# A two-layer graph network on one core: layer 1 with six slots of split pairs, filled two ahead, and its bias as three bfloat16 rows

## The chip, the core and the metric

The kernel runs on one core of a Trainium2 chip, as one program. The metric is the device time in microseconds. Five engines work side by side and wait for each other on semaphores: TensorE (PE) for matrix products, VectorE (DVE), ScalarE (ACT), GpSimd (POOL), and SyncE (SP), which here issues transfers and passes on that they have landed. DMA engines move data between HBM and the on-chip memory.

## The reference, cut to what matters

There are 6250 nodes with 512 features and 100000 edges, ordered by `dst`. `dst` is skewed: low nodes have many more edges than high ones.

```python
h = relu(layernorm(x))
x = x + layer0(h, edge_attr_8, src, dst, W, b, w_att_src, w_att_dst)   # attention over edges
h = relu(layernorm(x))
# layer 1:
neigh = segment_sum(h[src], dst) / max(deg, 1)[:, None]
y = h @ W_self.T + neigh @ W_neigh.T + bias
y = layernorm(y) * gamma + beta
x = x + y
```

## The kernel before

Edges are taken in order, 128 at a time, and two such groups make a pair; there are 392 pairs. Nodes are taken in 49 tiles of 128. A tile d owns the pairs `lo` to `hi` that hold its edges; the last pair of a tile is the first of the next. `bounds` reads both from a table at run time. Tile 0 has some 56 pairs after its first, tiles beyond 32 have 4 or 5.

**Layer 1, the sums over edges.** POOL gathers the rows `h[src]` of a pair from HBM with two indirect DMAs (L656) into one of 8 places of `g_ring`. It needs the pair's indices in `idx_ring` (staged by ACT, L728) and a free place, freed when DVE has subtracted (semaphore `lo1`). SP turns landings into the semaphore `in1`, in order (L571 to L574). ACT copies the pair to `hi_r` in fp32r (`split`, L825 to L829), which rounds it, and DVE writes `lo_r = g_ring - hi_r` (`new_pair1`, L1673). PE then adds `one_hot.T @ hi_r` and `one_hot.T @ lo_r` into the tile's bank for each half of the pair (`add1`, L1093). The one-hot matrices are made by DVE (`hot_rest`, L1610), with one buffer for each half. `hi_r` and `lo_r` have 3 slots (`WORK`), and ACT and DVE work one pair ahead of the one-hots.

**Order by hand.** Each engine runs the tiles in a written order. PE in tile d (`tile1`, L1144): the first pair; the own term of tile d-2 (`own1`: the bias product L1128 and four products L1130); the second pair; half of the neighbour products (L1139); the third pair; the other half; the transposes of tile d-1; the rest of the pairs. ACT does its tile work (`between1`, L869: `hT` and `mT` copies, square root, means, loads and stores) and then `new_pair1` for pairs one ahead, each of which waits by `slot_free` until the first pair of the tile and pair u-2 are done on PE. DVE makes the second pair's one-hots, then its tile work (`between1`, L1692), then one-hots and subtraction in turn.

**The bias** is added by a product of one row of ones and `row_bias`, both fp32 (L1128). Layer 1's weights and rows are loaded by SP after it has passed on all landings of layer 0 (L565 to L570), into `scan`, which is last read at the start of layer 0's sums, when PE transposes the coefficients (L1049). PE waits for them at L1091.

Of the kernel before, what the change touches and what calls it, by code (L numbers as in the profile page):

```python
# [13 lines left out]
F32 = mybir.dt.float32  # L14
# [10 lines left out]
P = 128  # L25
# [20 lines left out]
RING = 8  # L46
WEIGHED, WORK = 5, 3
ACT_HEADS = 4
AHEAD = 2
GW = 2 * DIM  # L50
# [22 lines left out]
def gnn_kernel(nc, x, src, dst, dist, w0t, b0, att_src, att_dst, wst, wnt, bias, gamma, beta, out):  # L73
# [17 lines left out]
    with ctx:  # L91
        def sb(name, shape, dt=F32):
            return ctx.enter_context(nc.sbuf_tensor(name, shape, dt))
# [17 lines left out]

        src_e = sb("src_e", [P, TILES + 2 * (RING + 1)], I32)
        src_g = sb("src_g", [P, TILES], I32)
# [55 lines left out]
        with nc.sbuf_tensor("msg", [P, WEIGHED * GW], F32) as msg:  # L169
            pass  # L170
        hi_r = sb("hi_r", [P, WORK * GW], F32R)
        lo_r = sb("lo_r", [P, WORK * GW], F32R)
        mT = [sb(f"mT{k}", [P, DIM]) for k in range(2)]
# [5 lines left out]

        below = hn[0][0:64, 0:PAIRS]  # L180
        src_c = ex_buf[0:ROWS, 0:ROW_EDGES].bitcast(I32)
        dst_c = ex_buf[0:ROWS, ROW_EDGES:2 * ROW_EDGES].bitcast(I32)
# [36 lines left out]
        row_bias, row_gamma, row_beta = (scan[:, (2 * KC + q) * DIM:(2 * KC + q + 1) * DIM] for q in range(3))  # L219
        ones_r = cont[:, :]  # L220
        ex3 = ex_buf[:, :].rearrange("p (t h) -> p t h", h=EW)
# [180 lines left out]

        def slot_free(eng, firsts, u, done_f, done_b):

            wait(eng, done_f, firsts)
            wait(eng, done_b, u)

        def load_row(eng, row, of, signal):
# [4 lines left out]
        def _(sp):  # L413
# [144 lines left out]

            with sp.Fori(0, PAIRS // RING) as i:
                for k in range(RING):  # L560
                    sp.wait_ge(g_in[k], 32 * (i + 1))
                    sp.sem_inc(in0, 1)  # L562
            sp.sem_inc(in0, AHEAD - 1)

            sp.dma_start(ws.rearrange("p (k n) -> p k n", k=KC),  # L565
# [5 lines left out]
            with sp.Fori(0, PAIRS // RING) as i:  # L571
                for k in range(RING):
                    sp.wait_ge(g_in[k], 32 * (i + 1) + 32 * (PAIRS // RING))
                    sp.sem_inc(in1, 1)  # L574


# [99 lines left out]
        def _(act):  # L676
# [148 lines left out]
            def split(u):  # L825

                act.wait_ge(in1, u + 1)
                act.activation(ring(hi_r, u, WORK, GW), ring(g_ring, u, RING, GW), ACT.Copy).then_inc(hi1, 1)  # L828
                stage(u + RING, idx1)  # L829

            def new_pair1(d, u):
                slot_free(act, d + 1, u, done_f1, done_b1)
                split(u)
# [51 lines left out]
            def tile1(d, k):  # L885
                lo, hi = bounds(act, d)
                between1(d, k, lo)
                rest_of(act, lo, hi, lambda u: new_pair1(d, u + 1))

            load_h1(0, 0)  # L890
            load_h1(1, 1)
            for u in range(2):
                split(u)
# [10 lines left out]
        def _(pe):  # L904
# [182 lines left out]

            pe.wait_ge(m_one, 1)
            pe.sem_inc(done_a1, 1)
# [3 lines left out]
            def add1(k, one_hot, u, t, start):  # L1093
                for part in (hi_r, lo_r):
                    last = mm(ps[k][:, :], one_hot[:, :], part[:, bass.ds((u % WORK) * GW + t * DIM, DIM)],  # L1095
                              start=start and part is hi_r, stop=True, skip_group_check=True)
                return last
# [26 lines left out]
            def own1(d, k):  # L1124

                pe.wait_ge(m_hT, d + 1)
                wait(pe, n_yn, d - 1)
                mm(ps[6 + k][:, :], ones_r, row_bias[0:1, :], start=True, stop=False)  # L1128
                for c in range(KC):
                    last = mm(ps[6 + k][:, :], hT[k][:, c * P:(c + 1) * P], ws[:, c * DIM:(c + 1) * DIM],  # L1130
                              start=False, stop=False)
                last.then_inc(m_self, 1)
# [50 lines left out]
        def _(dve):  # L1183
# [489 lines left out]
            def new_pair1(u):  # L1673

                dve.wait_ge(hi1, u + 1)
                tt(ring(lo_r, u, WORK, GW), ring(g_ring, u, RING, GW), ring(hi_r, u, WORK, GW).bitcast(F32),  # L1676
                   ALU.subtract).then_inc(lo1, 1)
# [22 lines left out]
            def tile1(d, k):  # L1700
                lo, hi = bounds(dve, d)

                def hots(u):
                    hot_rest(u, k, ohr_rest, hot_a1, hot_b1, done_a1, done_b1)

                def body(u):
                    hots(u)
                    new_pair1(u + 1)
                def between():
                    between1(d, k)  # L1710
                    if in_tiles(d + 1):
# [36 lines left out]
```

## Time and profile before

| | us |
|---|---|
| runs shown | 3302.5, 3316.0, 3320.0 |
| median | 3315.97 |
| the profiled execution | 3318.13 |
| its span, first to last instruction | 3316.3 |

| engine | busy us | share of the span |
|---|---|---|
| PE, products | 2734.7 | 82% |
| POOL | 2308.8 | 70% |
| DVE | 2160.7 | 65% |
| ACT | 1319.3 | 40% |

All times are in microseconds from the span's start unless marked ns. Layer 0's sums run from about 885 to 1968, layer 1's from 1978 to the end. "Busy" leaves out register, branch and semaphore instructions. A wait is put down to the event that came last by the profile. PEclk is the clock that PE was granted, 1.00 being 2.4 GHz and 0.50 1.2 GHz. The ends of PE's products are modelled, so starts are the better measure.

### The profile page before, as it was taken

To read this page: it belongs to the slowest core of one execution; us is meant where nothing else is said; L and a number is where in the kernel's file an instruction comes from. 1 tells how busy PE (TensorE), PEld (TensorE's weight loads), DVE (VectorE), ACT (ScalarE), POOL (GpSimd) and SP (SyncE) were. 2 spreads that over 40 slices of the span, in tenths; PEclk is the share of its full clock that TensorE was granted. 3 is DMA by queue.
4 is the path that set the end of the run, shared out by engine and by line. 5 is a ranking of instruction groups with operands and counts; after the bars stand their busy time and mean duration, and the time that the engine had idled before them with its cause. 6 is when DMAs were issued, how large, how long until landed. Compare 5 with 4: busy or idle time off the path is not lost.

```text
span 3316.3 us, 69830 instructions
## 1 busy us (share of the span) xinstructions
PE 2734.7 (82%) x11615; PEld 1538.8 (46%) x11616; DVE 2160.7 (65%) x4390; ACT 1319.3 (40%) x3738; POOL 2308.8 (70%) x2074
## 2 busy tenths in 40 slices
PE   6887999871499999999999966677788888888997
PEld 2434776550255555555555433334444444444443
DVE  7786665454766666666666765556667777666665
ACT  2330000001345555555666653334444454444443
POOL 3556777775477777777777648887878877766561
PEclk9997998775699999999999985557788999989898
DMA  4553443320367777777777766566666677656552
GB/s 116 136 148 91 118 120 95 77 47 6 111 197 203 214 216 221 229 230 233 239 240 231 228 217 172 170 172 180 187 203 200 201 213 218 201 177 191 165 176 90
DMA packets 237136, 570.23 MB, mean 172 GB/s; under 512 B 69163, under 2 KB 69164, under 8 KB 236970
## 3 DMA queue, kind: packets, MB, share of 16 engines
q0 software_dynamic: 137984, 412.77, 44.4%
q10 hardware_dynamic: 65538, 132.16, 12.1%
q1 hardware_dynamic: 33576, 24.88, 2.7%
q8 instruction: 12, 0.20, 0.0%
q14 instruction: 26, 0.21, 0.0%
HBM read 515.71 MB, written 52.54 MB: 171 GB/s over the span
## 4 chain that ended last, share of the span: by engine, by line
PE 40%; issue 19%; POOL 13%; DVE 11%; DMA 9%; DVEq 3%; ACT 2%; ACTq 1%; POOLq 0%; SPq 0%
PE bank L1095 11%; PE bank L1059 11%; POOL es_r L637 9%; PE bank L1130 7%; DMA g_ring<-h_tab,idx_ring 6%; PE bank L1139 5%; POOL g_ring L656 4%; PE bank L1128 2%; PE bank L958 2%; DVE st L1204 1%; PE bank L1061 1%; DMA xt<-x 1%; DVE lo_r L1676 1%; DVE ohr_rest L1445 1%; DVE hn L1628 1%
## 5 line engine op out<-in xcount | busy, mean ns | idle before, releaser
L656 POOL DMA_INDIRECT g_ring<-h_tab,idx_ring x1568 | 1771.7, 1130 | 672.2 <-issue 406.1
L1059 PE MATMUL bank<-msg,oh_rest 128*128 x1560 | 855.2, 637 | 69.8 <-DVE oh_rest L1445 53.8
L828 ACT ACTIVATE hi_r<-g_ring (+1 forms) x392 | 414.3, 1058 | 624.7 <-PE bank L1095 325.9
L1676 DVE TENSOR_TENSOR lo_r<-g_ring,hi_r (+1 forms) x392 | 480.2, 1225 | 199.4 <-ACT hi_r L828 180.6
L1095 PE MATMUL bank<-hi_r,ohr_rest 128*128 x780 | 424.5, 544 | 188.2 <-DVE ohr_rest L1445 187.9
L751 ACT ACTIVATE msg<-g_ring,coef (+1 forms) x1572 | 418.2, 336 | 284.4 <-SPq L562 164.8
L637 POOL DMA_INDIRECT es_r<-es_tab,st_i x392 | 408.1, 1041 | 131.1 <-issue 128.1
L1061 PEld LDWEIGHTS bank<-ex_buf,oh_rest 128*128 128x128 f32 x1560 | 296.4, 190 | 373.2 <-issue 373.2
L1599 DVE TENSOR_TENSOR msg<-g_ring,coef (+1 forms) x393 | 377.6, 961 | 134.6 <-SPq L562 84.9
L1445 DVE TENSOR_SCALAR oh_rest<-iod,dst_e 128x128 f32<-128x128 f32 x780 | 237.9, 314 | 213.1 <-PE bank L1061 180.6
L1445 DVE TENSOR_SCALAR ohr_rest<-iod,dst_e 128x128 fp32r<-128x128 f32 x780 | 213.6, 296 | 238.5 <-PE bank L1095 216.3
L1095 PE MATMUL bank<-lo_r,ohr_rest 128*128 x780 | 352.1, 451 | 0.0
L1095 PEld LDWEIGHTS bank<-hi_r,ohr_rest 128*128 128x128 f32 x780 | 169.5, 217 | 367.0 <-issue 345.4
L1007 PE MATMUL bank<-es,g_ring 128*128 128x200 bf16 x2352 | 302.0, 271 | 0.0
L1059 PEld LDWEIGHTS bank<-msg,oh_rest 128*128 128x128 f32 x1560 | 235.1, 190 | 85.9 <-issue 85.1
L1130 PE MATMUL bank<-scan,hT 128*128 128x512 f32 x392 | 230.7, 743 | 0.0
L1061 PE MATMUL bank<-ex_buf,oh_rest 128*128 x1560 | 222.6, 215 | 0.0
L723 ACT COPY ex_buf<-edf 128x512 f32<-128x512 f32 (+1 forms) x13 | 8.2, 633 | 535.8 <-DVE edf L1518 535.8
L1007 PEld LDWEIGHTS bank<-es,g_ring 128*128 128x128 bf16 x2352 | 197.7, 104 | 47.5 <-issue 11.8
L728 ACT COPY idx_ring<-src_e (+1 forms) x800 | 145.6, 184 | 137.9 <-DVE scan L1533 49.1
L1095 PEld LDWEIGHTS bank<-lo_r,ohr_rest 128*128 128x128 f32 x780 | 174.6, 224 | 43.9 <-issue 22.5
L958 PE MATMUL bank<-g_ring,hT 128*128 128x512 f32 x392 | 183.7, 614 | 0.0
(187 smaller groups left out, 2820.1 us busy)
## 6 DMA issues: line engine op xcount, KB each, us to landing
ex_buf<-node_tab ACTq DMA_DIRECT2D x49, 512.0 KB
g_ring<-h_tab,idx_ring POOLq DMA_INDIRECT x1568, 3.8
xt<-x ACTq DMA_DIRECT2D x94, 256.0 KB, 3.7
h_tab<-ho SPq DMA_DIRECT2D x49, 256.0 KB, 2.9
ex_buf<-low_rows ACTq DMA_DIRECT2D x49, 256.0 KB
x_tab<-hn ACTq DMA_DIRECT2D x49, 256.0 KB, 4.2
h_tab<-ho ACTq DMA_DIRECT2D x49, 256.0 KB
ho<-h_tab ACTq DMA_DIRECT2D x49, 256.0 KB, 4.2
```

Source lines behind the costliest of these rows:

```text
L637: pool.indirect_dma_start(es_r[k][:, c * HEADS:(c + 1) * HEADS], None, es_tab, bass.IndirectOffsetOnAxis(ap=st_i[k][:, c:c + 1], axis=0)). ...
L656: pool.indirect_dma_start(g_ring[:, k * GW + t * DIM:k * GW + (t + 1) * DIM], None, table, bass.IndirectOffsetOnAxis(ap=idx_ring[:, 2 * m ...
L751: last = act.activation(msg[:, bass.ds((u % WEIGHED) * GW + col, HEAD_DIM)], g_ring[:, bass.ds((u % RING) * GW + col, HEAD_DIM)], ACT.Copy ...
L828: act.activation(ring(hi_r, u, WORK, GW), ring(g_ring, u, RING, GW), ACT.Copy).then_inc(hi1, 1)
L1007: last = mm(o, ohv[k][q][:, edges], es3[:, (3 * q + m) * SPREAD:(3 * q + m + 1) * SPREAD], start=False, stop=(q == 1 and m == 2), skip_gro ...
L1059: mm(ps[k][:, :], one_hot[:, :], msg[:, bass.ds((u % WEIGHED) * GW + t * DIM, DIM)], start=start, stop=True, skip_group_check=True)
L1061: return mm(ps[2 + k][:, 0:EW], one_hot[:, :], ex_buf[:, bass.ds((2 * u + t) * EW, EW)], start=start, stop=True, skip_group_check=True)
L1095: last = mm(ps[k][:, :], one_hot[:, :], part[:, bass.ds((u % WORK) * GW + t * DIM, DIM)], start=start and part is hi_r, stop=True, skip_gr ...
L1130: last = mm(ps[6 + k][:, :], hT[k][:, c * P:(c + 1) * P], ws[:, c * DIM:(c + 1) * DIM], start=False, stop=False)
L1445: return ts(o, iod[k][:, :], dst_e[:, bass.ds(2 * u + t, 1)], None, ALU.is_equal)
L1599: tt(msg[:, bass.ds((u % WEIGHED) * GW, heads * HEAD_DIM)].rearrange("p (a e) -> p a e", e=HEAD_DIM), g_ring[:, bass.ds((u % RING) * GW, h ...
L1676: tt(ring(lo_r, u, WORK, GW), ring(g_ring, u, RING, GW), ring(hi_r, u, WORK, GW).bitcast(F32), ALU.subtract).then_inc(lo1, 1)
```

## The change

- `hi_r` and `lo_r` have six slots (`SPLIT`) and lie in `ex_buf` and `coef`, which layer 0 has done with. Their old place keeps its size as `past_msg`.
- ACT and DVE work two pairs ahead (`EARLY`). ACT's split of a pair waits only for a count of PE's steps; `slot_free` goes. Three pairs are split before the first one-hots, and the index table has two more columns.
- SP loads the weights and the three rows of layer 1 as soon as the coefficients have been transposed, ahead of passing on layer 0's landings.
- The bias is split by DVE into three bfloat16 rows at partitions 0, 32 and 64 of a zeroed tile of 96 rows; ones stand in the same rows of `ones_b`. The bias product is one bfloat16 product over 96 rows.

```diff
-WEIGHED, WORK = 5, 3
+WEIGHED, WORK, SPLIT = 5, 3, 6
-AHEAD = 2
+AHEAD, EARLY = 2, 2
-        hi_r = sb("hi_r", [P, WORK * GW], F32R)
-        lo_r = sb("lo_r", [P, WORK * GW], F32R)
+        past_msg = sb("past_msg", [P, 2 * WORK * GW])
+        hi_r = ex_buf[:, 0:SPLIT * GW].bitcast(F32R)
+        lo_r = coef[:, 0:SPLIT * GW].bitcast(F32R)
-        ones_r = cont[:, :]
+        spare = 2 * KC * DIM + 3 * DIM
+        bias_b = scan[0:96, spare:spare + DIM // 2].bitcast(BF16)
+        ones_b = scan[0:96, spare + DIM // 2:spare + DIM // 2 + P // 2].bitcast(BF16)
...
# SP, ahead of passing on in0
+            sp.wait_ge(t_bt, -(-TPC // 4))
             sp.dma_start(ws...), sp.dma_start(wn...), three load_row   (moved here)
...
# SP, at the end
+            sp.sem_inc(in1, EARLY - 1)
...
# ACT
             def new_pair1(d, u):
-                slot_free(act, d + 1, u, done_f1, done_b1)
+                act.wait_ge(done_b1, u - SPLIT + 1 + WORK)
                 split(u)
-                rest_of(act, lo, hi, lambda u: new_pair1(d, u + 1))
+                rest_of(act, lo, hi, lambda u: new_pair1(d, u + EARLY))
-            for u in range(2):
+            for u in range(EARLY + 1):
                 split(u)
...
# PE
-            pe.wait_ge(m_one, 1)
+            pe.wait_ge(m_one, 14)
-                mm(ps[6 + k][:, :], ones_r, row_bias[0:1, :], start=True, stop=False)
+                mm(ps[6 + k][:, :], ones_b, bias_b, start=True, stop=False)
...
# DVE
                 def body(u):
                     hots(u)
-                    new_pair1(u + 1)
+                    new_pair1(u + EARLY)
-                second_then_rest(dve, lo, hi, hots, between, body, after=lambda u: new_pair1(u + 1))
-            dve.memset(ones_r, 1.0).then_inc(m_one, 1)
-            for u in range(2):
+                second_then_rest(dve, lo, hi, hots, between, body, after=lambda u: new_pair1(u + EARLY))
+            dve.wait_ge(s_w1, 80)
+            dve.memset(bias_b, 0.0).then_inc(m_one, 1)
+            dve.memset(ones_b, 0.0).then_inc(m_one, 1)
+            dve.wait_ge(m_one, 2)
+            for m in range(3):
+                copy(part_b, rest_f if m else row_bias[:, :]).then_inc(m_one, 1)
+                dve.wait_ge(m_one, 4 * m + 3)
+                tt(rest_f, rest_f if m else row_bias[:, :], part_b, ALU.subtract).then_inc(m_one, 1)
+                copy(bias_b[32 * m:32 * m + 1, :], part_b[32 * m:32 * m + 1, :]).then_inc(m_one, 1)
+                dve.memset(ones_b[32 * m:32 * m + 1, :], 1.0).then_inc(m_one, 1)
+                dve.wait_ge(m_one, 4 * m + 6)
+            for u in range(EARLY + 1):
                 new_pair1(u)
```

## Rows read from the trace of the kernel before

**Rows 1.** The page: the span.

```profile
span 3316.3 us, 69830 instructions
```

**Rows 2.** Table of stretches: length, PE, PEld, DVE, ACT, POOL busy (instructions), PEclk, DMA, GB/s.

```profile
2150.00:2200.00 50.00, 33.48 (x78) 19.62 (x76) 27.01 (x52) 18.90 (x33) 40.24 (x33) 0.57 0.60 168
2700.00:2750.00 50.00, 43.64 (x149) 24.46 (x148) 36.74 (x72) 24.39 (x43) 39.94 (x34) 1.00 0.69 203
2850.00:2900.00 50.00, 45.40 (x128) 23.54 (x129) 33.20 (x69) 20.87 (x38) 35.63 (x31) 0.90 0.66 203
```

**Rows 3.** Waits from 2000 to 2230: in total, times, longest.

```profile
ACT hi_r L828 <- SPq L574: 143.5, 74, 2.4
```

**Rows 4.** Waits from 2860 to 3260.

```profile
ACT hi_r L828 <- PE bank L1095: 147.8, 56, 7.3
...
POOL g_ring L656 <- DVE lo_r L1676: 95.2, 31, 5.7
```

**Rows 5.** Chain of waits: pieces (start, us, what), and its shares from 2800 to 3303.

```profile
2708.14 4.29 DMA g_ring<-h_tab,idx_ring
...
2715.54 1.19 PE bank L1095 x4
...
2717.78 3.63 PE bank L1130 x8
...
2809.50 1.20 PE bank L1095 x4
...
2871.76 2.00 PE bank L1128 x2
2891.43 1.05 PE bank L1128 x2
...
2911.85 6.68 PE bank L1130 x8
...
by line: PE bank L1095 29.3%; PE bank L1130 26.4%; PE bank L1139 19.5%; issue 7.2%; PE bank L1128 7.1%; DVE lo_r L1676 3.2%; PE bank L1116 2.4%; PE bank L1121 2.3%; DVE ohr_rest L1445 1.3%; DVEq L1676 0.7%; DVEq L1445 0.4%; DVE st L1204 0.1
```

**Rows 6.** Order of time in tile 0: start, us, instruction, idle before and its end.

```profile
2193.64 1.23 DVE L1676 TENSOR_TENSOR lo_r<-g_ring,hi_r  x1 [1.49 <-ACT hi_r L828]
2194.14 1.55 POOL L656 DMA_INDIRECT g_ring<-h_tab,idx_ring  x1 [0.30 <-issue]
2195.99 0.95 POOL L656 DMA_INDIRECT g_ring<-h_tab,idx_ring  x1 [0.30 <-issue]
```

**Rows 7.** Order of time on PE at the start of tile 27.

```profile
2888.36 0.50 PE L1095 MATMUL bank<-hi_r,ohr_rest 128*128 x1 [0.79 <-DVE ohr_rest L1445]
...
2890.57 0.39 PE L1095 MATMUL bank<-lo_r,ohr_first 128*128 x1
2890.80 0.40 PE L1095 MATMUL bank<-hi_r,ohr_first 128*128 x1
```

**Rows 8.** Groups by line: count, busy, mean ns, idle before; L1128 from 2800 to 3303.

```profile
L1128 PE MATMUL bank<-scan,cont 1*128 1x512 f32 x56 | 37.8, 759 | 0.2 <-ACT hT L839 0.2
...
L1388 DVE CAST ed<-ed_n 128x392 bf16<-128x392 f32 x1 | 0.5, 541 | 0.0
...
L1628 DVE TENSOR_TENSOR hn<-hn,xt 128x512 f32<-128x512 f32 x49 | 33.0, 673 | 0.0
...
L656 POOL DMA_INDIRECT g_ring<-h_tab,idx_ring x1568: 943/949/1992, 865.8 to 3252.1; - x196
```

**Rows 9.** Order of time between the layers.

```profile
1978.54 0.95 POOL L656 DMA_INDIRECT g_ring<-h_tab,idx_ring  x1 [30.87 <-DMA h_tab<-ho]
...
1984.51 1.23 DVE L1676 TENSOR_TENSOR lo_r<-g_ring,hi_r 128x1024 fp32r<-128x1024 f32 x1 [9.60 <-ACT hi_r L828]
...
1989.59 0.79 PE L1095 MATMUL bank<-hi_r,ohr_first 128*128 x1 [21.87 <-DVE ohr_first L1445]
```

**Rows 10.** Order of time at layer 0's start, and SP's last issue.

```profile
878.53 0.33 PE L1049 MATMUL bank<-ident,scan 128*128 128x128 f32 x1 [0.54 <-DVE ex_buf L1585]
...
881.36 2.75 DVE L1599 TENSOR_TENSOR msg<-g_ring,coef 128x768 f32<-128x768 f32 x3
...
1954.62 0.44 SPq L409 DMA_DIRECT2D scan<-beta  x1
```

More of the change, by code:

```diff
@@ L110, in gnn_kernel @@
         row_ad = sb("row_ad", [P, DIM])
-        src_e = sb("src_e", [P, TILES + 2 * (RING + 1)], I32)
+        src_e = sb("src_e", [P, TILES + 2 * (RING + EARLY)], I32)
         src_g = sb("src_g", [P, TILES], I32)
@@ L401, in tile_done @@
             eng.wait_ge(done_b, lo + WORK)
-        def slot_free(eng, firsts, u, done_f, done_b):
-            wait(eng, done_f, firsts)
-            wait(eng, done_b, u)
         def load_row(eng, row, of, signal):
@@ L556, in _ @@
             move(TPC - 1, 0, TPC // 2)
[L559 to L563, printed above, removed]
+            sp.wait_ge(t_bt, -(-TPC // 4))
             sp.dma_start(ws.rearrange("p (k n) -> p k n", k=KC),
@@ L572, in _ @@
                 for k in range(RING):
+                    sp.wait_ge(g_in[k], 32 * (i + 1))
+                    sp.sem_inc(in0, 1)
+            sp.sem_inc(in0, AHEAD - 1)
+            with sp.Fori(0, PAIRS // RING) as i:
+                for k in range(RING):
                     sp.wait_ge(g_in[k], 32 * (i + 1) + 32 * (PAIRS // RING))
                     sp.sem_inc(in1, 1)
+            sp.sem_inc(in1, EARLY - 1)
         @block.gpsimd
@@ L827, in split @@
                 act.wait_ge(in1, u + 1)
-                act.activation(ring(hi_r, u, WORK, GW), ring(g_ring, u, RING, GW), ACT.Copy).then_inc(hi1, 1)
+                act.activation(ring(hi_r, u, SPLIT, GW), ring(g_ring, u, RING, GW), ACT.Copy).then_inc(hi1, 1)
                 stage(u + RING, idx1)
             def new_pair1(d, u):
-                slot_free(act, d + 1, u, done_f1, done_b1)
+                act.wait_ge(done_b1, u - SPLIT + 1 + WORK)
                 split(u)
@@ L1094, in add1 @@
                 for part in (hi_r, lo_r):
-                    last = mm(ps[k][:, :], one_hot[:, :], part[:, bass.ds((u % WORK) * GW + t * DIM, DIM)],
+                    last = mm(ps[k][:, :], one_hot[:, :], part[:, bass.ds((u % SPLIT) * GW + t * DIM, DIM)],
                               start=start and part is hi_r, stop=True, skip_group_check=True)
@@ L1675, in new_pair1 @@
                 dve.wait_ge(hi1, u + 1)
-                tt(ring(lo_r, u, WORK, GW), ring(g_ring, u, RING, GW), ring(hi_r, u, WORK, GW).bitcast(F32),
+                tt(ring(lo_r, u, SPLIT, GW), ring(g_ring, u, RING, GW), ring(hi_r, u, SPLIT, GW).bitcast(F32),
                    ALU.subtract).then_inc(lo1, 1)
@@ L1715, in between @@
                         hot_first(1, d + 1, hi, 1 - k, ohr_first, hot_f1, done_f1)
-                second_then_rest(dve, lo, hi, hots, between, body, after=lambda u: new_pair1(u + 1))
-            dve.memset(ones_r, 1.0).then_inc(m_one, 1)
-            for u in range(2):
+                second_then_rest(dve, lo, hi, hots, between, body, after=lambda u: new_pair1(u + EARLY))
+            part_b, rest_f = ex_buf[:, 6 * GW:6 * GW + DIM // 2].bitcast(BF16), ex_buf[:, 6 * GW + DIM // 2:6 * GW + DIM // 2 + DIM]
+            dve.wait_ge(s_w1, 80)
[10 more added lines that the diff above has]
+            for u in range(EARLY + 1):
                 new_pair1(u)
```

## The prediction

> **What bounds the kernel now.** I read layer 1 in four steps: where GpSimd (POOL) is full, who waits in each stretch, the chain of waits, and then single tiles in order of time. Layer 1 begins at about 1978 us and ends with the span at 3316.3 us [rows 1].
>
> The table of 50 us stretches shows two regimes [rows 2]. At 2150 and at 2700 us POOL is busy for 40 of 50 us with 33 or 34 gathers. Each gather is followed by a gap of 0.30 us in which it waits for nothing, so 34 of them make 10 us more: POOL has no idle time. From 2850 to 2900 it makes 31, and TensorE (PE) is busy for 45.4 of 50 us. The waits agree: from 2000 to 2230 ACT's split waits 143.5 us for SP, that is for landed gathers, [rows 3]. From 2860 to 3260 POOL waits 95.2 us for `lo_r` to free ring places and ACT's split waits 147.8 us for PE [rows 4]. So the first regime runs at the rate of the gathers and the second at the rate of PE. The border is in the chain: its last piece of gather landing begins at 2708.14 us, in tile 17, and then it goes by PE's products to the end [rows 5]. Tile 18 starts at 2715.5. PE's time for a tile is now above POOL's. After that some waits of ACT are still put down to SP, but they have the lengths (1.50, 2.38 us) of its waits for PE, while POOL gains on PE there. I read them as waits for PE's slots with SP's signal as the last event.
>
> Why the gathers take so long is seen in the first tile [rows 6]. Gathers take 0.95 and 1.55 us by turns, with 0.30 us gaps: 3.08 to 3.1 us a pair. The longer one (2194.14) started during DVE's `lo_r` subtraction (2193.64 to 2194.87) and ended 0.82 us after it. Later 34 gathers in 50 us give 2.94 us a pair [rows 2].
>
> **The change part by part.**
>
> *Bias row in bfloat16.* Today L1128 multiplies one fp32 row by `row_bias`, in two records, once a tile. In a tile at the full granted clock (1.00, the 2.4 GHz level) it takes 1.05 us of the chain (2891.43), in one at the half level 2.00 us (2871.76) [rows 5]. The chain from 2800 to 3303 gives L1128 7.1% of 503 us, 35.7 us, for 28 products of two records each [rows 5, 8]: 1.28 us each. The new product has one pass over 512 columns with 96 rows. Its price isn't in the trace. Bounds: nothing, and half of today's (one of two equal passes, 0.52 us at full clock). The nearest row in columns is an fp32r product of 512 columns, whose starts lie 0.23 us apart (2890.57 to 2890.80) [rows 7], so I take 0.23. That is 22% of 1.05, leaves 7.8 of 35.7 us and saves **27.9 us** (17.9 to 35.7). DVE keeps up: in these tiles it waits for PE before the one-hots of the third pair, by 0.5 us or more, and PE asks for them only after a further dense product, so an earlier product moves everything behind it.
>
> The five tiles 18 to 22 run from 2715.5 to 2809.5 [rows 5], 18.8 us each, with 6 pairs each, of which POOL needs 17.6 us. They may each give 0.82 us, 4.1 in all, and the gathers allow 5.7. I take **3.5** (0 to 4.1). Before tile 18 the same saving lies under the gathers and gives nothing.
>
> *Six slots, two ahead.* The split now waits only for the pair 5 back, and DVE subtracts one pair further ahead. This adds no instruction per pair. What it frees is ACT's wait for PE (147.8 us) and POOL's for `lo_r` (95.2 us) [rows 4], but in the second regime neither is on the path: when PE wants a pair it has been split, and PE's own gaps at a tile's end (0.79 us at 2888.36) wait for the one-hots of DVE, which come behind a 1.23 us subtraction in DVE's order [rows 6, 7]. DVE has as many of both as before. In the first regime POOL has no idle time to give. There the deeper lookahead costs once: DVE's program puts `lo_r` of pair u+2 ahead of the one-hots of u+1, so PE runs a pair further behind the landing. ACT too does the split of the second pair ahead before the copies for PE's dense work, and these queue behind it. At the border PE then has one pair more to do: between nothing and one landing period, 3.08 us; I take **+2.5**. Three splits ahead of the first one-hot also shift PE's first product by a pair (1989.6 to some 1992.6), inside that same lag.
>
> *Bias conversion on DVE.* Two memsets, then three rounds of cast, subtraction, one-row copy and memset: 14 instructions. From rows: cast of 392 columns 0.54 us, so some 0.6 to 0.7 for 512; subtraction of 512 columns 0.67 [rows 8]; a one-row copy no more than a cast, a memset some 0.2 (both estimates). With their waits 7 us, between 5 and 8. They stand where DVE idles for the 9.60 us before 1984.51, until the first split [rows 9]: hidden. Without that cover they would cost 7 us. They run while POOL issues its first gathers (1978.54 on) and can hold up one or two by the 0.6 us seen at 2194: I take **+0.5** (0 to 1.2). PE's wait for 14 instead of 1 has behind it only the first product, which needs the gathers anyway.
>
> The Trainium skill ("SBUF — State Buffer", Who interferes with whom) says that a DVE instruction with two SBUF inputs contends with a GpSimd instruction that reads SBUF, and that casts in a two-port mode take the shared ports. The stretched gather at 2194.14 agrees for the first; by the second the casts too would hold up gathers, which leaves the sum in the same half microsecond.
>
> *Weights loaded in layer 0.* SP now waits for the last transposes of the coefficients, issues five transfers, and only then forwards landings. Past SP's forwarding of `in0` are moved: 2 weight loads and 3 rows; five issues like the one at 1954.62 (0.44 us) take some 2.5 us [rows 10]. The last transpose group lies at 878.5 and the first weighing at 881.36 [rows 10], so the forwarding is late by some 0.5 us: **+0.5** (0 to 2.5). The 2.75 MB then share the DMA engines with gathers while the first 8 pairs are already issued, a lead that PE has to use up first. At the old place nobody waited: the last issue was at 1954.62 and PE's first product at 1989.6, behind stored tiles and gathers [rows 9, 10]. Moving it gives nothing.
>
> **Sum.** −27.9 −3.5 +2.5 +0.5 +0.5 = −27.9 us. The profiled execution took 3318.1 us (span 3316.3), so 3290.2. The median of the runs shown is 3316.0, 2.1 us lower: **3288**.
>
> **Rivals.**
>
> *A. The clock stays up.* In 16 of 28 own-term products after 2800 us (L1130) the clock is at the half level for part, 5.1 to 6.7 us in the chain (6.68 at 2911.85) instead of 3.63 (2717.78) [rows 5]. Their excess sums to 31 us. It falls where PE has gaps at a tile's end. If fewer short products or another order kept it up, 3288 − 31 = 3257. For it: a one-row product disappears. Against: in tile 26 PE's clock had fallen at 2870, before L1128 began at 2871.76. Chance 0.13.
>
> *B. The clock falls in more tiles.* The same gaps now stand in a shorter tile. If the other 12 own-term products fell too, at 2.5 us each, +30: 3318, no change. For it: gaps of 0.79 us stand in fast tiles too [rows 7]. Chance 0.10. The Trainium skill ("TensorE: Matmul & The Clock Gate", A second HAM failure mode) says that small idle spots between groups of products can make the clock swing; with it every tile would be such a tile. The trace shows both kinds.
>
> *C. Slower: the gathers.* 238 pairs (tiles 0 to 17) pass at the gathers' rate. If the new order puts `lo_r` in a worse place against them, a gather takes longer: rows show 1.55 us for one that met it, and 1.99 at most [rows 6, 8]. A quarter microsecond more per pair is 238 × 0.25 = 59 us: 3347. It decides from 0.19 us a pair (45 us). For it: the measured 0.6 us per meeting. Against: in the steady state landing, split and subtraction follow each other as before, whatever pair they serve. Chance 0.08.
>
> *D. The saving is hidden.* If something beside the product sets the second regime (ACT's copies of `hT`, DVE's tile work), only some 5 us come: 3311. Against: before this product PE waited only 0.2 us for `hT` in all [rows 8]. Chance 0.07.
>
> A deep gain from the slots (the 95 us of POOL) I leave inside A's edge, as PE is 90% busy there.
>
> **How the numbers follow.** The forecast has 0.62 and its own range is 3270 to 3303: the bounds of the product (8 to 10 us each way), of the lag and issue terms (3 us), and some clock falls of 2.8 us more or fewer. With A down to 3256 and D up to 3312, 0.82 is covered. No change means within 0.5%, 16.6 us, about what a measurement of this kernel can tell: faster is under 3299.4. Faster: 0.56 of the forecast and A, 0.69. Same: the forecast's slow edge 0.06, B and D, 0.23. Slower: C, 0.08.
>
> **What would show it.** Right: the bias product has one record a tile of 0.2 to 0.5 us; the stretch 2000 to 2700 still has 33 to 34 gathers in 50 us; tiles with 5 pairs at full clock take 16.7 instead of 17.5 us; DVE's casts end before the first split; PE's first product comes 3 us later. Wrong: gather counts that differ by one or more in 50 us (C), a granted clock from 2850 on that differs from 0.91 by over 0.03 (A, B), or a wait of the bias product (D).

## The result, and the profile of the changed kernel

The changed kernel takes 3249.39 us (median of 4 runs, 3246.19 to 3253.32), the kernel before beside it 3314.51 us (4 runs): ratio 0.984, 95% interval 0.9804 to 0.9876. By the medians that is 65 us faster where 28 were forecast, and the new median lies below the range, which began at 3256. The ratio and its interval are worth 53 us (41 to 65): the four runs of the kernel before lie high, as its medians beside the experiments are 3301 to 3312 us. Ratios and intervals, unlike the medians, leave out two slow runs: one of `e4_wide_fp32`, 4209.08 us at a granted clock of 0.55 and not explained, and one of the kernel before beside e9 to e11, 3321.97 us at 0.882. The profiled execution has a span of 3245.5 us instead of 3316.3 [rows 1].

Here are the stretches of the changed kernel that answer to [rows 2], with the columns as there.

```profile
2150.00:2200.00 50.00, 33.58 (x76) 19.82 (x76) 27.30 (x53) 18.91 (x33) 40.25 (x33) 0.57 0.61 169
2700.00:2750.00 50.00, 41.48 (x142) 23.28 (x140) 37.81 (x78) 26.37 (x47) 39.94 (x34) 1.00 0.71 216
2850.00:2900.00 50.00, 43.81 (x147) 24.95 (x146) 37.17 (x76) 24.94 (x46) 39.95 (x34) 0.97 0.74 222
2850.00:3200.00 350.00, 310.93 (x1050) 176.90 (x1049) 263.27 (x530) 173.84 (x317) 249.46 (x206) 0.99 0.67 205
```

The last of these stretches in the kernel before:

```profile
2850.00:3200.00 350.00, 315.57 (x926) 165.69 (x926) 229.88 (x459) 151.94 (x275) 218.49 (x185) 0.91 0.59 181
```

At 2150 nothing has moved: POOL is full with 33 gathers. From 2850 to 3200 PE is busy for about as long as before (311 against 316 us) but gets through 1050 products by the trace's count instead of 926, and POOL through 206 gathers instead of 185. The granted clock is 0.99 instead of 0.91. An estimate from this: L1128 takes 1.05 us at full clock and 2.00 at the half level, about double, so where PE sets the pace a stretch of length L at a mean clock c loses about (1 − c) × L, 9% of it before and 1% now.

The chain of waits of the changed kernel (start, us, what), from 2850 to 2960, and its shares from 2790 to 3232:

```profile
2857.93 3.43 PE bank L1130 x8
...
2873.95 3.44 PE bank L1130 x8
...
2891.25 4.36 PE bank L1130 x8
```

```profile
by line: PE bank L1095 31.4%; PE bank L1130 21.8%; PE bank L1139 21.0%; issue 8.7%; DVE coef L1676 3.9%; PE bank L1116 2.6%; PE bank L1121 2.5%; DMA g_ring<-h_tab,idx_ring 1.8%; PE bank L1128 1.7%; DVE ohr_rest L1445 1.5%; DVEq L1676 0.8%; 
```

Against [rows 5]: the bias product L1128 falls from 7.1% to 1.7% of the chain. The own-term products L1130, after 2800 mostly 5.1 to 6.7 us before, are now 3.4 us in nearly every tile. In the whole chain from tile 23 on, three of them are above 4.2 us, against 16 before.

The waits of the changed kernel from 2860 to 3260 (total, times, longest), which answer to [rows 4]; POOL's wait for DVE has left the head of the list:

```profile
ACT sd L851 <- DVE mv L1207: 109.7, 23, 5.3
...
POOL g_ring L656 <- issue: 52.6, 163, 2.1
...
ACT ex_buf L828 <- PE bank L1095: 35.3, 30, 2.7
```

The order of time between the layers (the changed kernel names `hi_r` as `ex_buf` and `lo_r` as `coef`), and at the start of layer 0; they answer to [rows 9, 10]:

```profile
1973.26 0.27 DVE L1720 MEMSET scan<- 96x256 uint32 x1
...
1977.03 1.02 POOL L656 DMA_INDIRECT g_ring<-h_tab,idx_ring  x1 [31.46 <-DMA h_tab<-ho]
...
1978.25 0.17 DVE L1728 MEMSET scan<- 1x128 bf16 x1
...
1983.18 1.23 DVE L1676 TENSOR_TENSOR coef<-g_ring,ex_buf 128x1024 fp32r<-128x1024 f32 x1 [4.77 <-ACT ex_buf L828]
...
1991.33 0.79 PE L1095 MATMUL bank<-ex_buf,ohr_first 128*128 x1 [25.12 <-DVE ohr_first L1445]
```

```profile
878.20 0.49 SPq L407 DMA_DIRECT2D scan<-beta  x1
...
879.02 2.69 DVE L1599 TENSOR_TENSOR msg<-g_ring,coef 128x768 f32<-128x768 f32 x3 [1.41 <-SPq L567]
```

The conversion of the bias runs from 1973.26 to 1978.42 and DVE is still idle for 4.77 us behind it. PE starts 14.30 us after the first gather instead of 11.05. In layer 0 the first weighing waits 1.41 us for SP.

To see where the 70.8 us of the span went, I took the start of each tile's first product from the order of time on PE. Length in us of the stretches between tile starts:

| kernel | tiles 0-2 | 3-17 | 18-22 | 23-47 |
|---|---|---|---|---|
| before | 296.9 | 429.0 | 94.0 | 463.0 |
| after | 296.9 | 420.9 | 91.4 | 404.0 |
| after, another execution (`e9_after_again`) | 293.4 | 431.9 | 93.3 | 400.8 |

The start of the sums costs 1.7, tiles 3 to 17 give 8.1, tiles 18 to 22 give 2.6, tiles 23 to 47 give 59.0, and the rest after the last tile's start gives 2.9. The 8.1 can't be told from the spread: two executions of the changed kernel differ by 11 there, and the second takes longer there than the kernel before. Of the other 62.7 us, 59.0 lie in tiles 23 to 47. A tile of 5 pairs without a fall of the clock takes 16.53 instead of 17.50 us, which makes 24 us in 25 tiles. The other 35 I put down to half-clock time. Of the six tiles that took over 20 us (23, 24, 26, 28, 30 and 36), tiles 26 and 30 now take 16, tile 36 takes 17.7, and tiles 23, 24 and 28 still 19.2 to 20.2. All this is one execution of each kernel, and that of the kernel before is a long one (3318 us).

### The profile page after: what moved, and what is told of

It reads as the page before. It is cut to its first block, busy times and chain, and to the rows that moved or that the text cites. A ratio compares the mean times of both kernels' runs of the same rounds, so it can differ in the third digit from the quotient of the medians.

```text
span 3245.5 us, 69748 instructions
## 1 busy us (share of the span) xinstructions
PE 2647.2 (82%) x11566; PEld 1522.8 (47%) x11567; DVE 2157.2 (66%) x4404; ACT 1319.7 (41%) x3740; POOL 2304.0 (71%) x2074
## 4 chain that ended last, share of the span: by engine, by line
PE 29%; issue 21%; DMA 15%; POOL 15%; DVE 10%; ACT 4%; DVEq 3%; ACTq 2%; SPq 1%; POOLq 0%
DMA g_ring<-h_tab,idx_ring 11%; POOL es_r L637 9%; PE bank L1059 8%; PE bank L1095 8%; POOL g_ring L656 6%; PE bank L1130 4%; PE bank L1139 4%; PE bank L958 2%; DMA xt<-x 2%; DMA es_r<-es_tab,st_i 1%; DVE st L1204 1%; DMA st_i<-src_g 1%; DVE coef L1676 1%; PE bank L1061 1%; ACT ex_buf L828 1%
## 5 line engine op out<-in xcount | busy, mean ns | idle before, releaser
L1676 DVE TENSOR_TENSOR coef<-g_ring,ex_buf (+1 forms) x393 | 481.4, 1225 | 239.7 <-ACT ex_buf L828 219.5
L828 ACT ACTIVATE ex_buf<-g_ring (+1 forms) x393 | 415.0, 1057 | 489.2 <-SPq L573 442.4
L1095 PE MATMUL bank<-ex_buf,ohr_rest 128*128 x780 | 432.9, 555 | 207.5 <-DVE ohr_rest L1445 207.5
L1095 PE MATMUL bank<-coef,ohr_rest 128*128 x780 | 360.6, 462 | 0.0
L1095 PEld LDWEIGHTS bank<-ex_buf,ohr_rest 128*128 128x128 f32 x780 | 174.2, 223 | 389.7 <-issue 366.6
L1095 PEld LDWEIGHTS bank<-coef,ohr_rest 128*128 128x128 f32 x780 | 180.3, 231 | 44.5 <-issue 20.5
L1130 PE MATMUL bank<-scan,hT 128*128 128x512 f32 x392 | 184.6, 615 | 0.0
L1139 PE MATMUL bank<-scan,mT 128*128 128x512 f32 x392 | 183.7, 592 | 0.0
```

The lines of the kernel that those rows point to most:

```text
L828: act.activation(ring(hi_r, u, SPLIT, GW), ring(g_ring, u, RING, GW), ACT.Copy).then_inc(hi1, 1)
L1095: last = mm(ps[k][:, :], one_hot[:, :], part[:, bass.ds((u % SPLIT) * GW + t * DIM, DIM)], start=start and part is hi_r, stop=True, skip_g ...
L1676: tt(ring(lo_r, u, SPLIT, GW), ring(g_ring, u, RING, GW), ring(hi_r, u, SPLIT, GW).bitcast(F32), ALU.subtract).then_inc(lo1, 1)
```

## The experiments

What had to be told apart: whether the part that I had not counted comes from the bias product's length, from what kind of product it is, from the slots and the order, or from the moved weights. Later runs ask what then holds the tiles and the first regime. All ratios are against the kernel before on the same chip, whose medians there were 3302.0 us (runs e1 to e4), 3301.2 (e5 to e8), 3305.4 (e9 to e11) and 3312.2 (e12).

### The parts alone

**`e1_bias_only`**: the kernel before with the bias part alone.

```diff
-                mm(ps[6 + k][:, :], ones_r, row_bias[0:1, :], start=True, stop=False)
+                mm(ps[6 + k][:, :], ones_b, bias_b, start=True, stop=False)
...
# and DVE's conversion of the bias, as in the changed kernel
```

> The kernel before with the bias product alone changed to one bfloat16 product over 96 rows (three slots, one ahead, weights at the old place). Theory P (the one-row fp32 product is what brings the clock down in half of the tiles): the granted clock from 2850 us on is 0.97 or more, own-term products of over 4.5 us become 3 or fewer of the last 26, and the time falls by 50 to 60 us against before. Theory S (the new clock comes from the slots and the lookahead): the clock stays near 0.91, some 13 to 16 own-term products stay above 4.5 us, and the time falls by some 25 to 30 us, the price of the product alone.

Measured: 3245.07 us, ratio 0.9846 (0.978 to 0.9911).

**`e2_slots_only`**: six slots and two ahead, with the old bias product and the weights at their old place.

```diff
-WEIGHED, WORK = 5, 3
+WEIGHED, WORK, SPLIT = 5, 3, 6
-AHEAD = 2
+AHEAD, EARLY = 2, 2
...
-                slot_free(act, d + 1, u, done_f1, done_b1)
+                act.wait_ge(done_b1, u - SPLIT + 1 + WORK)
```

> The kernel after with the old one-row fp32 bias product and the weights loaded at the old place: six slots and two ahead alone. Theory P: the clock from 2850 us on stays near 0.91 and the time changes by 0 to -12 us (the tiles up to 22 came 10.6 us earlier in the changed kernel). Theory S: the clock rises to 0.97 and the time falls by 35 to 45 us. The prediction's own step (a lag of one pair) would give +1 to +3 us.

Measured: 3310.76 us, ratio 1.0037 (1.0007 to 1.0067).

**`e3_late_weights`**: the changed kernel with the weights and rows loaded at the old place.

```diff
-            sp.wait_ge(t_bt, -(-TPC // 4))
+            with sp.Fori(0, PAIRS // RING) as i:
+                for k in range(RING):
+                    sp.wait_ge(g_in[k], 32 * (i + 1))
+                    sp.sem_inc(in0, 1)
+            sp.sem_inc(in0, AHEAD - 1)
...
# the two weight loads and three rows stand behind this, as in the kernel before
```

> The kernel after with the weights loaded at the old place, the end of layer 0. Both theories: within 4 us of the kernel after, as nobody waited for the weights there. If the early load had a part in the gain (fewer transfers at the border of the layers), it is slower than after by more, and PE's first product of layer 1 comes later against layer 0's last.

Measured: 3244.82 us, ratio 0.9817 (0.9744 to 0.989).

**`e7_six_slots_one_ahead`**: the changed kernel with one pair of lookahead.

```diff
-AHEAD, EARLY = 2, 2
+AHEAD, EARLY = 2, 1
...
-            sp.sem_inc(in1, EARLY - 1)
```

> The kernel after with the lookahead back at one pair and the six slots kept. If the prediction's lag step is right (two ahead costs once, at most one landing period), PE's first product of layer 1 comes some 3 us earlier against the first gather and the time is 0 to 3 us under after. If two ahead feeds PE better at the tiles' borders, it is slower than after by 3 us or more, and PE's waits for the subtraction grow.

Measured: 3246.03 us, ratio 0.9824 (0.9787 to 0.9862).

The table of stretches from 2850 to 3200, first e1, then e2 (PEclk is the column after POOL):

```profile
2850.00:3200.00 350.00, 310.18 (x1050) 176.19 (x1050) 263.76 (x529) 175.38 (x319) 253.92 (x208) 0.99 0.68 207
```

```profile
2850.00:3200.00 350.00, 315.11 (x934) 166.45 (x933) 231.22 (x462) 151.24 (x278) 215.97 (x184) 0.91 0.59 181
```

The bias part alone is the whole gain, clock included: with it 1050 products at 0.99, without it 934 at 0.91. The slots alone give nothing; their interval leaves a loss of 2 to 22 us, where 0 to 12 us of gain were expected with the clock at 0.91. In the profiled execution of e2 tiles 23 to 47 take 450.2 us against 463.0, at the same clock of 0.91, so some 13 us of such a stretch can be the difference between two executions. Neither the lookahead nor the place of the weights, taken back from the changed kernel, makes a difference that these runs can tell from none. In e2 ACT's waits for PE fall from 133.7 us in the same stretch of the kernel before, POOL's for DVE stay at its 80.6, and the end doesn't move (waits of e2 from 2860 to 3200):

```profile
POOL g_ring L654 <- DVE coef L1674: 80.2, 26, 5.8
ACT ex_buf L826 <- PE bank L1093: 77.2, 27, 7.1
```

### Length or kind of the product

**`e4_wide_fp32`**: the kernel before with an fp32 bias product of the old one's columns and passes, over 96 rows of which 95 are zero.

```diff
-                mm(ps[6 + k][:, :], ones_r, row_bias[0:1, :], start=True, stop=False)
+                mm(ps[6 + k][:, :], ones_f, bias_f, start=True, stop=False)
...
+            dve.memset(bias_f, 0.0).then_inc(m_one, 1)
+            dve.memset(ones_f, 0.0).then_inc(m_one, 1)
+            dve.wait_ge(m_one, 2)
+            copy(bias_f[0:1, :], row_bias[0:1, :]).then_inc(m_one, 1)
+            dve.memset(ones_f[0:1, :], 1.0).then_inc(m_one, 1)
```

> The kernel before with its fp32 bias product made over 96 rows, 95 of them zero, so that it takes the same two records and the same 1.05 us at full clock but uses 96 rows of the array. Theory P in the form that the rows count: the clock from 2850 us on is 0.97 or more and the time falls by 25 to 35 us at an unchanged length of the product. In the form that only the length of the tile and the phase count: as before, within 8 us, clock near 0.91. Theory S: as before.

Measured: 3263.84 us, ratio 0.9878 (0.9792 to 0.9964). The time falls by 38 us by the medians, by 12 to 69 by the interval.

**`e5_one_row_bf16`**: the changed kernel with a bf16 product over one row; the other two parts of the bias are left out.

```diff
-                mm(ps[6 + k][:, :], ones_b, bias_b, start=True, stop=False)
+                mm(ps[6 + k][:, :], ones_b[0:1, :], bias_b[0:1, :], start=True, stop=False)
```

> The kernel after with the bfloat16 bias product over one row instead of 96; the second and third parts of the bias are left out of the sum. Theory P1 (any one-row product brings the clock down): several of the last 26 own-term products take over 4.5 us, clock from 2850 us on 0.93 or less, slower than after by 15 us or more. Theory P2 (it is the time spent in a one-row product that counts, 1.05 us before and 0.22 us here): clock 0.97 or more, within 5 us of after.

Measured: 3255.92 us, ratio 0.9866 (0.9813 to 0.9919). That is 6.5 us above the changed kernel's median, where at most 5 were expected, with the clock up as expected.

**`e6_no_bias`**: the kernel before without the bias product; the bias is left out of its result.

```diff
-                mm(ps[6 + k][:, :], ones_r, row_bias[0:1, :], start=True, stop=False)
                 for c in range(KC):
-                              start=False, stop=False)
+                              start=(c == 0), stop=False)
```

> The kernel before without any bias product; the bias is left out of the result. It measures the new product by its absence: with the clock up (both theories of P), the 25 tiles from 23 to 47 take 0.22 us a tile less than in the bias-only kernel, 400.3 - 5.5 = 395 us, and the time is 5 to 9 us under it. If the shorter tile made the clock fall by its gaps (the prediction's rival B), the clock from 2850 on would be under 0.95 here.

Measured: 3233.4 us, ratio 0.9795 (0.9751 to 0.984).

**`e8_double_one_row`**: the kernel before with a second one-row fp32 product, of a row of zeros.

```diff
                 mm(ps[6 + k][:, :], ones_r, row_bias[0:1, :], start=True, stop=False)
+                mm(ps[6 + k][:, :], ones_r, ex_buf[0:1, 6 * GW:6 * GW + DIM], start=False, stop=False)
...
+            dve.memset(ex_buf[0:1, 6 * GW:6 * GW + DIM], 0.0).then_inc(m_one, 1)
```

> The kernel before with a second one-row fp32 product in each tile, of a zero row, which adds nothing to the sum: the suspected cost doubled. Its own length is 1.05 us at full clock, 28 us over the PE-bound tiles. Theory P: the clock falls in more tiles too (over 17 of the last 26 own-term products above 4.5 us, clock from 2850 on 0.88 or less), so 40 to 65 us slower than before. If only the length mattered: 25 to 33 us slower at clock 0.91.

Measured: 3382.45 us, ratio 1.0241 (1.0203 to 1.028). The sizes expected under theory P missed: the loss is 81 us and not 40 to 65, the clock from 2850 on is 0.89 and not 0.88 or less, and 16 of the last 26 own-term groups are above 4.5 us, not over 17 (14 in the kernel before).

| kernel | bias product | tiles 23-47 | PEclk 2850 to 3200 |
|---|---|---|---|
| before | fp32, 1 row | 463.0 | 0.91 |
| `e8_double_one_row` | fp32, 1 row, twice | 492.7 | 0.89 |
| `e2_slots_only` | fp32, 1 row | 450.2 | 0.91 |
| `e4_wide_fp32` | fp32, 96 rows | 413.8 | 1.00 |
| `e5_one_row_bf16` | bf16, 1 row | 407.6 | 0.99 |
| after | bf16, 96 rows | 404.0 | 0.99 |
| `e1_bias_only` | bf16, 96 rows | 400.3 | 0.99 |
| `e6_no_bias` | none | 393.2 | 0.99 |

e4's rows: first the bias product of one tile in the order of time on PE, then the table of stretches from 2850 to 3200.

```profile
2860.76 1.02 PE L1130 MATMUL bank<-ex_buf,scan 96*128 96x512 f32 x2
```

```profile
2850.00:3200.00 350.00, 311.45 (x1036) 177.38 (x1035) 256.97 (x511) 168.83 (x306) 240.21 (x208) 1.00 0.66 202
```

This is the pair of runs that decides. The columns, the passes, the place in the order and the number type are the same. The height of the operands differs, and with it where they lie in the on-chip memory (`ones_f` in `scan` instead of `cont`, `bias_f` in `ex_buf` instead of `scan`); no run varies that alone, though e8's second product reads `ex_buf` too. Over 96 rows the 25 tiles take 49 us less, with the clock at 1.00 in the table. Not all of it is clock: from its start to the start of the own-term group the product takes 0.86 us over 96 rows (2860.76 to 2861.62) and 1.05 over one (the kernel before, 2891.36 to 2892.41), and a tile of 5 pairs at full clock takes 17.13 us instead of 17.50. That is some 9 us in 25 tiles, an estimate, and leaves some 40 for the clock. The opposite step, a second one-row product (e8), adds 29.7 us to those tiles, 21.6 to tiles 18 to 22 and 18.3 to tiles 3 to 17. The clock goes from 0.91 to 0.89 behind 2850, and from 2715 to 2810, where it is 1.00 in the kernel before, to 0.87. In e8's chain of waits from 2850 to 3200 the own-term group varies as before:

```profile
2867.37 6.45 PE bank L1131 x8
2889.69 5.33 PE bank L1131 x8
2912.03 6.31 PE bank L1131 x8
2932.65 3.63 PE bank L1131 x8
```

A one-row product of 0.22 us (e5) leaves the clock up, as does none at all (e6). So one row alone doesn't do it; it takes the old product's fp32 passes over one row as well, and e5 changes type and length together. Why the chip answers so isn't shown; the runs show the dependence alone. Nor does the product do it by itself: PE's gaps have a part too; the falls that are left in the changed kernel begin behind them, as shown below.

e5 has one more thing: its own-term group at full clock is 3.63 us as before, where after and e4 have 3.43 and 3.44. In the kernel before, the weight load of the own term begins only with the group itself, at 2892.41 (weight loads of tile 27):

```profile
2891.36 0.29 PEld L1128 LDWEIGHTS bank<-scan,cont 1*128 1x128 f32 x2 [0.37 <-issue]
2892.41 0.30 PEld L1130 LDWEIGHTS bank<-scan,hT 128*128 128x128 f32 x2 [0.76 <-issue]
```

In the changed kernel two of these loads begin with the bias product at 2873.56, ahead of the group at 2873.79:

```profile
2873.56 0.10 PEld L1128 LDWEIGHTS bank<-scan 96*128 96x128 bf16 x1 [0.27 <-issue]
2873.56 0.42 PEld L1130 LDWEIGHTS bank<-scan,hT 128*128 128x128 f32 x2
```

A group behind a product over one row is 0.19 to 0.20 us longer, in fp32 as in bf16.

What the clock costs, though not what lowers it, is also seen in the spread of the kernel before. 41 runs of it beside the experiments, on four chips, go from 3272.6 us at a mean granted clock of 0.895 to 3320.9 at 0.884, and a least-squares line through them falls by 31 us for each 0.01. If PE sets the pace and time at the half level does half the work, 0.01 of a 3300 us span is worth 33.

### What holds the tiles when the clock stays up

**`e9_after_again`**: the changed kernel as it is, beside the next two.

> The kernel after, unchanged, on the same chip as the next two, as their yardstick: 0.982 to 0.986 of before, clock from 2850 on 0.98 or more.

Measured: 3251.07 us, ratio 0.9846 (0.9797 to 0.9895).

**`e10_front_loaded`**: in each tile DVE does a second subtraction behind the one-hots of the fourth pair, and none behind the last pair's.

```diff
...
+                with dve.If(lo + 2 < hi):
+                    body(at(3))
...
+                with dve.If(lo + 3 < hi):
+                    new_pair1(at(4) + EARLY)
+                    with dve.If(lo + 4 < hi):
+                        with dve.Fori(lo + 4, hi) as u:
+                            hots(u)
+                            new_pair1(u + EARLY + 1)
...
+                    hots(hi)
```

> The kernel after, with one of DVE's subtractions moved inside each tile: behind the one-hots of the fourth pair DVE subtracts two pairs, and none behind the one-hots of the last. At full clock PE waits for one-hots at a tile's end by 0.3 and 0.8 us, because they stand behind a 1.23 us subtraction. If DVE's order sets the tile's end (the reading of the prediction), a tile of 5 pairs takes 15.7 to 16.0 us instead of 16.5, and the time falls by 10 to 25 us against after. If the tile is bound by PE's branches and issue instead, nothing changes (within 5 us).

Measured: 3232.34 us, ratio 0.9791 (0.9743 to 0.9839).

The time fell by 19 us against e9 by the medians, within the 10 to 25 expected, but by luck: the expected mechanism missed. A tile of 5 pairs at full clock takes 16.6 to 16.7 us, not 15.7 to 16.0, against 16.5 to 16.6 in the changed kernel. In the tile that ends at 3112.81 the wait for the last one-hots went, and a wait of 1.29 us for nothing that the profile shows stands before the first product of the next tile. Tiles 23 to 47 take 407.2 us. The gain lies in tiles 3 to 17 (406.6 us against 431.9 in e9 and 420.9 in the other profiled execution of the changed kernel), where the gathers set the pace: 408 gathers from 2000 to 2600 instead of 394, with a mean of 1173 ns instead of 1222. It is clear of the spread, as the longest of six runs (3235.52) is shorter than the shortest of e9's six (3243.9). Why one subtraction moved inside a tile shortens gathers I didn't separate.

**`e11_short_sub`**: the changed kernel with the subtraction on 256 of 1024 columns; the low parts of the other columns are left out.

```diff
-                tt(ring(lo_r, u, SPLIT, GW), ring(g_ring, u, RING, GW), ring(hi_r, u, SPLIT, GW).bitcast(F32),
-                   ALU.subtract).then_inc(lo1, 1)
+                tt(lo_r[:, bass.ds((u % SPLIT) * GW, GW // 4)], g_ring[:, bass.ds((u % RING) * GW, GW // 4)],
+                   hi_r[:, bass.ds((u % SPLIT) * GW, GW // 4)].bitcast(F32), ALU.subtract).then_inc(lo1, 1)
```

> The kernel after, with DVE's subtraction made over 256 of 1024 columns; the low parts of the other columns are left stale, so the output is wrong by them. It prices the meeting of subtraction and gather. If the subtraction is what stretches the gathers in the first regime, gathers take 0.95 to 1.1 us there (mean 1.20 now), 37 to 40 come in 50 us instead of 34, and tile 18 starts 90 to 140 us earlier. If something else does (the queue or the memory), the count stays 33 to 34. The PE-bound tiles get shorter too, as DVE is free sooner: up to 1.1 us each.

Measured: 3124.39 us, ratio 0.9469 (0.9407 to 0.953).

In tile 0 there are 40 gathers in 50 us instead of 33, none longer than 0.99 us. Tiles 0 to 2 take 243.3 us and tiles 3 to 17 take 369.0. The first regime is therefore set by how long the subtraction keeps gathers from ending, or by DVE's time as a whole, which e11 shortens as well; e12 tells these apart, as it gives DVE more to do. e11 gives the size of that prize, not a way to it.

**`e12_two_pieces`**: e10 with each subtraction as two instructions of 512 columns.

```diff
-                tt(ring(lo_r, u, SPLIT, GW), ring(g_ring, u, RING, GW), ring(hi_r, u, SPLIT, GW).bitcast(F32),
-                   ALU.subtract).then_inc(lo1, 1)
+                for half in range(2):
+                    part, of, hi = (buf[:, bass.ds((u % n) * GW + half * DIM, DIM)]
+                                    for buf, n in ((lo_r, SPLIT), (g_ring, RING), (hi_r, SPLIT)))
+                    last = tt(part, of, hi.bitcast(F32), ALU.subtract)
+                last.then_inc(lo1, 1)
```

> The front-loaded kernel (e10) with each subtraction made as two of 512 columns. A subtraction of 512 columns takes 0.69 us in these traces, so DVE works 0.15 us more a pair. The short subtraction (e11) showed that the length of the subtraction stretches the gathers. Theory L (a gather that comes into a subtraction waits only for that instruction's end, so that shorter ones cost it less): 35 to 37 gathers in 50 us in the first regime, the first three tiles 265 to 285 us instead of 296, and the time 20 to 60 us under e10. Theory T (what counts is DVE's total time with two on-chip inputs, as the two pieces follow at once): 33 to 34 gathers in 50 us and the time 0 to 15 us above e10, as DVE has more to do.

Measured: 3198.48 us (3190.73 to 3204.01), ratio 0.9675 (0.9636 to 0.9715). It is the fastest kernel here that computes everything, 51 us under the changed one. Of these, some 34 come beyond e10, by the pieces, and 17 by e10's order, though the two ran on different chips. DVE is busy for longer (33.82 instead of 27.95 us from 2150 to 2200 in e10) and the time falls all the same, so DVE's total time is not what sets the first regime. The order of time in tile 0, changed kernel, POOL and DVE:

```profile
2192.68 1.23 DVE L1676 TENSOR_TENSOR coef<-g_ring,ex_buf  x1 [1.43 <-ACT ex_buf L828]
2193.22 1.51 POOL L656 DMA_INDIRECT g_ring<-h_tab,idx_ring  x1 [0.30 <-issue]
...
2195.03 0.94 POOL L656 DMA_INDIRECT g_ring<-h_tab,idx_ring  x1 [0.30 <-issue]
```

The same place in e12:

```profile
2191.67 0.95 POOL L656 DMA_INDIRECT g_ring<-h_tab,idx_ring  x1 [0.30 <-issue]
2191.84 1.29 DVE L1679 TENSOR_TENSOR coef<-g_ring,ex_buf  x2 [0.90 <-ACT ex_buf L828]
2192.92 1.03 POOL L656 DMA_INDIRECT g_ring<-h_tab,idx_ring  x1 [0.30 <-issue]
```

In the changed kernel the gather that starts inside the subtraction ends at 2194.73, 0.82 us after the subtraction (2193.91). In e12 it starts inside the second piece and ends at 2193.95, again 0.82 us after that piece (2193.13), and the one at 2191.67 was under way before the first piece and isn't touched. So a gather waits for the instruction that it meets, not for the row of instructions: with a shorter one less is left to wait for. A pair takes 2.6 instead of 3.1 us, tiles 0 to 2 take 266.8 us (296.9 in the changed kernel, 296.3 in e10), and gathers pass in greater number from 2000 to 2600, groups by line, first the changed kernel, then e10, then e12:

```profile
L656 POOL DMA_INDIRECT g_ring<-h_tab,idx_ring x398 | 481.4, 1210 | 121.3 <-issue 115.2 <-ACT idx_ring L728 6.1
```

```profile
L656 POOL DMA_INDIRECT g_ring<-h_tab,idx_ring x408 | 478.5, 1173 | 124.3 <-issue 114.2 <-ACT idx_ring L728 9.4 <-DVE coef L1676 0.6
```

```profile
L656 POOL DMA_INDIRECT g_ring<-h_tab,idx_ring x432 | 469.3, 1086 | 131.6 <-issue 123.4 <-ACT idx_ring L728 8.2
```

The tiles that PE sets don't change (407.0 us). The Trainium skill ("SBUF — State Buffer", Summary: rules for kernel authors) says that of a DVE instruction with two SBUF inputs and a GpSimd instruction that reads SBUF the second to issue blocks until the first is done. The trace agrees for the gather: it is held up when it comes second and takes 0.95 us when it comes first. It doesn't agree for the subtraction: the one at 2191.84 starts inside the gather of 2191.67, which ends at 2192.62, and its two pieces take 1.29 us together, no longer than others, so nothing holds it up there.

## Why the prediction was wrong, step by step

**Two regimes: right; their border, at tile 17 or 18, moves.** The gathers' regime kept its 33 or 34 gathers in 50 us, and nothing was gained there that the spread doesn't cover. But a shorter tile brings PE nearer to the gathers: in the changed kernel the last landing of a gather in the chain begins at 2809.69, in tile 23, in its other execution (e9) at 2704.16.

**The bias product, −27.9: near, though made up otherwise.** At full clock the new product starts 0.23 us ahead of the next group, as taken, and 1.7% of 442 us are 7.5 us on the path where 7.8 were left. The 27.9 held some half-clock time, as they were worked out from 1.28 us a product where a product at full clock takes 1.05. I had not seen that the group behind it gets shorter too, by 0.2 us: a tile at full clock lost 0.97 us instead of 0.82, which is 24 us in 25 tiles.

**The clock, counted as before: the step that failed.** The sum priced a shorter product in a kernel whose granted clock stayed at 0.91, and left the clock to rival A with a chance of 0.13. What happened is rival A: I had worked it out as 31 us, and the tiles of the profiled executions show 35. Two things went wrong in giving it so little. I took as evidence against it that in tile 26 the clock had fallen at 2870, before L1128 began. That is so in only 5 of the 16 slowed own-term groups from tile 23 on (tiles 26, 28, 30, 36, 39). In 5 it falls during L1128 (38, 40, 44, 46, 47), and in 6 L1128 still takes its full-clock 1.05 us and the group behind it is slowed (23, 24, 25, 34, 42, 43), as in tile 24 of the kernel before:

```profile
2831.39 1.12 PE L1128 MATMUL bank<-scan,cont 1*128 1x512 f32 x2
2832.45 5.40 PE L1130 MATMUL bank<-scan,hT 128*128 128x512 f32 x8
```

And I put the falls down to PE's gaps at a tile's end alone. In tile 26 both kernels have the same two gaps. In the kernel before the clock falls behind them:

```profile
2867.60 0.50 PE L1095 MATMUL bank<-hi_r,ohr_rest 128*128 x1 [0.79 <-DVE ohr_rest L1445]
...
2869.90 0.58 PE L1095 MATMUL bank<-hi_r,ohr_first 128*128 x1 [1.11 <-issue]
2870.28 0.63 PE L1095 MATMUL bank<-lo_r,ohr_first 128*128 x1
```

In the changed kernel it stays up:

```profile
2854.21 0.49 PE L1095 MATMUL bank<-ex_buf,ohr_rest 128*128 x1 [0.82 <-DVE ohr_rest L1445]
...
2856.51 0.49 PE L1095 MATMUL bank<-ex_buf,ohr_first 128*128 x1 [1.12 <-issue]
2856.84 0.40 PE L1095 MATMUL bank<-coef,ohr_first 128*128 x1
...
2857.54 0.39 PE L1128 MATMUL bank<-scan 96*128 96x512 bf16 x1
2857.77 3.60 PE L1130 MATMUL bank<-scan,hT 128*128 128x512 f32 x8
```

That "gaps of 0.79 us stand in fast tiles too" was in my own text, for B; it spoke as much for A. Rival B didn't come: the gaps still stand at the tiles' ends and the clock is 0.99. The gaps aren't without part in it, though. What the changed kernel still has of falls from tile 23 on (at the start of tiles 24, 28, 32 and 36) begins at the border of two tiles, behind gaps such as the 0.83 and 1.16 us at tile 28, and none begins in or behind the bias product. The Trainium skill ("TensorE: Matmul & The Clock Gate", A second HAM failure mode) says that small idle spots between groups of products can make the clock swing. The trace shows them ahead of the falls that are left, and in tile 26 that they aren't enough by themselves.

**Tiles 18 to 22, −3.5:** 2.6 in the profiled execution, 0.7 in the second one. Inside its bounds.

**The lag of the deeper lookahead, +2.5:** PE starts 14.30 us after the first gather instead of 11.05, 3.25 later, one landing period as bounded. It comes from the lookahead: in e7, with six slots and one ahead, PE starts 11.07 us after the first gather. At the end nothing of it can be told: e7 and the changed kernel are 3246 and 3249 to 3251.

**Six slots give nothing: right.** In e2 ACT's waits for PE fell and POOL's for DVE didn't, and it shows no gain.

**Bias conversion, 7 us hidden, +0.5:** 5.2 us, hidden with 4.8 to spare. **Weights in layer 0, +0.5:** the weighing waits 1.41 us, above the value and within 0 to 2.5; e3 shows no difference at the end. **Rivals C and D:** the gathers from 2000 to 2600 have a mean of 1210 ns against 1227 before, and the bias product's saving came in full.

The sum by what was measured, on the spans of one profiled execution each: 24 for the length in 25 tiles, 35 for the clock, 3 for tiles 18 to 22, 3 at the end, less 2 at the start, is 63; with 8 that differ between two executions anyway, 71.

## What to carry to other kernels

Where TensorE sets the pace and its granted clock is not 1.00, ask of each product in the loop how many rows it is over and for how long, and price the clock as a term of the sum with the (1 − c) × L of its stretch, not as a remote rival. Here a row of bias was better added as a product over 96 rows, zeros included; whether that holds in another loop has to be measured there. And where GpSimd issues gathers beside VectorE's subtractions of two on-chip inputs, try them in shorter instructions, since here a gather waited for the end of the one that it met.

## What the runs showed of the hardware that was not expected

- With an fp32 product over 1 row in each tile the granted clock is 0.91 over 350 us, with one over 96 rows at the same point, of the same columns and passes, 1.00; with two over 1 row it is 0.89, with a bf16 one over 1 row 0.99.
- The group of products behind a product over one row takes 3.63 us instead of 3.43 or 3.44.
- In 41 runs of one kernel the time follows the mean granted clock with 31 us for 0.01.
- An indirect gather issued while a VectorE subtraction runs ends 0.82 us after that subtraction, with a piece of 0.65 us as with a whole one of 1.23. A subtraction that starts while a gather runs isn't held up. Halving the subtraction shortens a pair from 3.1 to 2.6 us.
